# Output projection of two row tiles moved into the last steps of attention

**Trace summary.** One profiled execution on the slowest core, in us unless ns is written; L12 is line 12 of the kernel. 1 busy time (PEld: TensorE's weight loads), 2 busy tenths in 40 slices (PEclk: granted clock), 3 DMA queues, 4 the chain that ended last, 5 costly groups with the idle time before them and its releaser, 6 DMA issues.

```text
span 1236.6 us, 27106 instructions; the slowest of 8 cores (1233.8 to 1236.6 us)
## 1 busy us (share of the span) xinstructions
PE 1156.5 (94%) x11298; PEld 641.0 (52%) x11298; DVE 747.2 (60%) x1607; ACT 984.7 (80%) x1219; POOL 178.7 (14%) x357
## 2 busy tenths in 40 slices
PE   3889989999999999999996999879999999999997
PEld 2566656656566565666654444433444444444443
DVE  7876443332434334343431689996888888888843
ACT  3449999999999999999999478887777777777720
POOL 4520010010100000000010344340111111111110
PEclk9999999999999999999999999999999999999999
DMA  9942543343533312111129664447333333443211
GB/s 260 276 149 55 102 71 58 58 86 61 92 57 70 65 32 52 27 32 27 33 50 171 225 199 155 147 127 161 110 109 112 110 111 112 128 128 111 77 68 69
DMA packets 62870, 128.00 MB, mean 104 GB/s; under 512 B 9238, under 2 KB 26134, under 8 KB 62108
## 3 DMA queue, kind: packets, MB, share of 16 engines
q1 hardware_dynamic: 53900, 101.10, 27.3%
q0 software_dynamic: 8848, 25.17, 13.0%
HBM read 117.84 MB, written 25.17 MB: 116 GB/s over the span
## 4 chain that ended last, share of the span: by engine, by line
PE 74%; DVE 12%; ACT 8%; DMA 3%; POOL 1%; issue 1%; SPq 0%; DVEq 0%; POOLq 0%; ACTq 0%
PE pW L898 18%; PE pF L825 14%; PE pjb L310 12%; PE S L403 9%; PE acc L456 9%; PE pjb L342 8%; ACT P L419 6%; DMA xst<-x_full 2%; DVE x L701 2%; PE pja L310 1%; DVE bst L229 1%; DVE bst L230 1%; DVE g L869 1%; DVE g L863 1%; DMA W<-wqkv 1%
## 5 line engine op out<-in xcount | busy, mean ns | idle before, releaser
L419 ACT ACTIVATE P<-S,biasT 128x1024 bf16<-128x1024 f32 (+1 forms) x576 | 563.0, 1083 | 21.2 <-PE S L403 19.5
L825 PE MATMUL pF<-xl2T,w1s 128*128 128x512 bf16 x1024 | 260.1, 383 | 11.2 <-ACT cu L840 11.2
L898 PE MATMUL pW<-w2s,hq 128*128 128x512 bf16 x1024 | 253.2, 380 | 3.0 <-ACT pW L923 3.0
L456 PEld LDWEIGHTS acc<-V,P 128*128 128x128 bf16 x4352 | 162.6, 97 | 53.0 <-DVE ctx L474 10.9
L403 PE MATMUL S<-Q,K 64*128 64x512 bf16 (+3 forms) x1280 | 174.9, 350 | 14.7 <-ACT P L419 12.8
L456 PE MATMUL acc<-V,P 128*128 128x66 bf16 x4352 | 180.0, 193 | 3.7 <-DVE ctx L474 2.0
L310 PE MATMUL pjb<-xlT,W 128*128 128x512 bf16 x648 | 167.1, 382 | 2.1 <-DVE kst L320 0.8
L825 PEld LDWEIGHTS pF<-xl2T,w1s 128*128 128x128 bf16 x1024 | 100.0, 99 | 132.3 <-ACT cu L840 13.2
L898 PEld LDWEIGHTS pW<-w2s,hq 128*128 128x128 bf16 x1024 | 100.2, 98 | 124.4 <-issue 4.0
L320 DVE CAST kst<-pjb 128x512 bf16<-128x512 f32 x81 | 56.0, 691 | 132.6 <-PE pjb L310 128.8
L840 ACT ACTIVATE cu<-pF,b1s 128x512 int32<-128x512 f32 x128 | 87.7, 685 | 58.7 <-PE pF L825 58.7
(11 more groups left out here) (80 smaller groups left out, 1079.8 us busy)
## 6 DMA issues: line engine op xcount, KB each, us to landing
w1s<-w1bf SPq DMA_DIRECT2D x128, 256.0 KB, 3.1
xst<-x_full SPq DMA_DIRECT2D x32, 512.0 KB, 10.1
K<-kst SPq DMA_DIRECT2D x128, 64.0 KB, 2.0
Q<-kst SPq DMA_DIRECT2D x128, 64.0 KB, 2.3
w1bf<-w POOLq DMA_DIRECT2D x32, 256.0 KB, 3.8
w2s<-w POOLq DMA_DIRECT2D x8, 1024.0 KB, 21.1
x<-x_full SPq DMA_DIRECT2D x16, 512.0 KB, 4.4
x2scr<-x SPq DMA_DIRECT2D x16, 512.0 KB, 3.0
```

What stands on the lines that cost most here:

```text
L419: t = put("scalar", lambda io: io.activation(out=P3[:, :, c0:512], in_=S[s][:].rearrange("p (o c) -> p o c", o=2)[:, :, c0:512], func=AF.E ...
L456: io.matmul(acc[:, q * 66:(q + 1) * 66], P[p][:, at:at + 128], zv[:, o, j, hh, :], start=st, stop=sp, skip_group_check=True),
L825: t = put("tensor", lambda io, c=c: io.matmul(pF[b][:], w1s[n % 4][:, c * 128:(c + 1) * 128], xl2T3[g][:, c, :], start=(c == 0), stop=(c = ...
L898: t = put("tensor", lambda io, ft=ft, hf=hf: io.matmul(pO[b][:, hf * 512:(hf + 1) * 512], slot_of(g, ft, tl), w2s[:, ft * 1024 + hf * 512: ...
```

**Old kernel.**

- time, median of 3 runs: 1239.48 us (1239.38 to 1240.03)
- profiled execution: time, span: 1238.13 us, 1236.6 us
- spans of the 8 cores: 1233.8 to 1236.6 us
- TensorE matmul busy: 1156.5 us (94%)
- ScalarE busy: 984.7 us (80%)
- VectorE busy: 747.2 us (60%)
- GpSimd busy: 178.7 us (14%)
- chain that ended last: TensorE 74%, VectorE 12%, ScalarE 8%, DMA 3%, GpSimd 1%

**Computes.**

```python
x = x + _layernorm(_L0_attn_ref(_layernorm(x, axis=-1), L0_attn_Wq, L0_attn_Wk, L0_attn_Wv, L0_attn_Wo, L0_attn_bo), axis=-1)
x = x + _layernorm(_L0_ffn_ref(_layernorm(x, axis=-1), L0_ffn_w1, L0_ffn_b1, L0_ffn_w2, L0_ffn_b2), axis=-1)
# attention, 16 heads of 64, n = 4096, d = 1024
scores = jnp.einsum('bhqd,bhkd->bhqk', q, k) - slopes[:, None, None] * dist
attn = jax.nn.softmax(jnp.where(causal, -jnp.inf, scores) / math.sqrt(HD), axis=-1)
ctx = jnp.einsum('bhqk,bhkd->bhqd', attn, v)
ctx = ctx.transpose(0, 2, 1, 3).reshape(b, n, d)
return ctx @ Wo + bo
```

**Patch.** Row tiles 0 and 1 get a generator, `c_early`, which runs one piece per pass of the attention loop after the last projection piece. The context is transposed into the projections' PSUM bank and copied out by VectorE; the projection is done in two halves of 512 columns, each in that one bank and each copied by VectorE to SBUF (`sume`); statistics and x2 read that copy. The loads of x for tiles 0 to 3 are issued when the projections end. The stretch of row tiles after attention starts at tile 2. `c_sta` and `c_x2` are as before except for the tile that they read.

```diff
+        EARLY = 2
+        def c_early(j):
+            t = None
+            for c in range(8):
+                t = put("tensor", lambda io, c=c: io.transpose(
+                    pjT[:, c * 128:(c + 1) * 128], ctx[:, j * D + c * 128:j * D + (c + 1) * 128], ident[:]),
+                    after=[ctx_t[HP - 1, 1, 0], pjs["free"][0]] if c == 0 else (), inc=(c == 7))
+            C[j, "left"] = t
+            yield
+            t = put("vector", lambda io: io.tensor_copy(out=ctxTe[j][:], in_=pjT[:]),
+                    after=[t, proj_end], inc=True)
+            pjs["free"][0] = C[j, "ct"] = t
+            yield
+            for hf in range(2):
+                sl = slice(hf * 512, (hf + 1) * 512)
+                for c in range(8):
+                    put("tensor", lambda io, c=c, hf=hf: io.matmul(
+                        pj_b[:], ctxTe[j][:, c * 128:(c + 1) * 128],
+                        wos[:, c * 1024 + hf * 512:c * 1024 + (hf + 1) * 512],
+                        start=(c == 0), stop=False),
+                        after=[C[j, "ct"], pjs["free"][0], t_wo] if c == 0 else ())
+                    if c == 3:
+                        yield
+                t = put("tensor", lambda io, sl=sl: io.matmul(
+                    pj_b[:], ones[:], borow[:, sl], start=False, stop=True), after=[t_brow], inc=True)
+                yield
+                pjs["free"][0] = C[j, "a"] = put("vector", lambda io, sl=sl: io.tensor_copy(
+                    out=sume[j][:, sl], in_=pj_b[:]), after=[t, proj_end], inc=True)
+                if hf == 1:
+                    C[j, "sum"] = sume[j]
+                    c_sta(j)
+                yield
+            c_x2(j)
...
+            if first_tiles:
+                next(first_tiles, None)
...
             if rest == 0 and t_w2 is None:
                 proj_end = ("t", cnt["t"])
+                first_tiles = itertools.chain(*(c_early(j) for j in range(EARLY)))
+                x2free = [[proj_end]] * 4
+                for j in range(4):
+                    c_load(j)
...
+        for _ in first_tiles:
+            pass
         t_att = att_end[HP - 1]
         t_ctx = ("v", cnt["v"])
...
-            if 0 <= n - 1 < NP:
+            if EARLY <= n - 1 < NP:
                 c_x2(n - 1)
+                pWfree[(n - 1) % 2] = C[n - 1, "read"]
                 yield
...
-        for j in range(4):
-            c_load(j)
-        c0(0)
-
-        for n in range(7):
+        c0(EARLY)
+
+        for n in range(EARLY, 7):
             for _ in c_parts(n):
                 pass
```

More of the change, by code:

```diff
@@ L159, in build_nc @@
     ctxT = [sb(f"ctxT{i}", 1024, BF16, R3 + (70 + 2 * i) * K) for i in range(2)]
+    ctxTe = [sb(f"ctxTe{i}", 1024, BF16, r + 2 * i * K) for i in range(2)]
+    sume = [sb(f"sume{i}", D, F32, r + (4 + 4 * i) * K) for i in range(2)]
     xl2 = [sb(f"xl2_{i}", D, BF16, R3 + (74 + 2 * i) * K) for i in range(2)]
@@ L186, in build_nc @@
         st_b.close()
+        st_e = contextlib.ExitStack()
+        pjT = ps(st_e, "pjT", 1024, BF16)
+        st_e.close()
         st_c = contextlib.ExitStack()
@@ L391, in build_nc @@
         put_at = lambda g, j: 128 if j == 4 * g + 3 else max(0, j - 4 * g) * 128
-        p_t, qk_t = {}, {}
+        p_t, qk_t, ctx_t = {}, {}, {}
         def qk(i):
@@ L477, in av @@
                 after=[tz], inc=True)
+            ctx_t[hp, hh, g] = accfree[0]
         units = {hp: proj_units(hp) for hp in range(HP)}
@@ L545, in build_nc, with c_load, c_sta @@
         t_b1 = t_bl
+        C = {}
+        t_x2s = {}
+        x2free = [None] * 4
+        EARLY = 2
+        def c_load(j):
+            C[j, "x"] = dma("sync", x2[j % 4][:], x_d[2 * j * 128:(2 * j + 1) * 128, :], f"xi{j % 4}",
+                            x2free[j % 4])
+        def c_sta(j):
+            k, tk = stats((C[j, "sum"][:, 0:512], C[j, "sum"][:, 512:1024]), [C[j, "a"]])
+            C[j, "k"] = k
+            C[j, "r"] = stats2(k, tk)
+            t = put("gpsimd", lambda io: io.tensor_scalar(
+                out=rs[k][:, 2:3], in0=mv[k][:, 0:1], scalar1=-1.0, scalar2=None, op0=ALU.mult), inc=True)
+            C[j, "nm"] = put("gpsimd", lambda io: io.tensor_tensor(
+                out=nmx[:, j:j + 1], in0=rs[k][:, 2:3], in1=rs[k][:, 0:1], op=ALU.mult), after=[t], inc=True)
@@ new lines, in c_x2 @@
+        def c_x2(j):
+            b, k = j % 4, C[j, "k"]
+            t = None
+            for hf in range(2):
+                sl = slice(hf * 512, (hf + 1) * 512)
+                t = put("vector", lambda io, sl=sl: io.scalar_tensor_tensor(
+                    out=x2[b][:, sl], in0=C[j, "sum"][:, sl], scalar=rs[k][:, 0:1], in1=x2[b][:, sl],
+                    op0=ALU.mult, op1=ALU.add), after=[C[j, "x"], C[j, "r"]], inc=True)
+            C[j, "read"] = t
+            slot_free[k] = [t, C[j, "nm"]]
+            t_x2s[j] = dma("sync", x2_d[j * 128:(j + 1) * 128, :], x2[b][:], f"xs{b}", [t])
+            k2, tk = stats((x2[b][:, 0:512], x2[b][:, 512:1024]), [t])
+            C[j, "k2"] = k2
+            C[j, "r2"] = stats2(k2, tk, neg=True)
@@ L565, in build_nc @@
         rest = sum(n for _, n, _ in todo)
-        t_w2 = None
+        t_w2, first_tiles = None, None
         until = len(steps) - 38
@@ L641, in build_nc @@
         ctxTfree, xl2free = [t_ctx, t_ctx], [t_ctx, t_ctx]
-        x2free = [[proj_end]] * 4
-        C = {}
-        t_x2s = {}
         t_x2T = {}
@@ L655, in c_transpose @@
             return u, tm
-        def c_load(j):
-            C[j, "x"] = dma("sync", x2[j % 4][:], x_d[2 * j * 128:(2 * j + 1) * 128, :], f"xi{j % 4}",
-                            x2free[j % 4])
         def c0(j):
@@ L683, in c_wo @@
             ctxTfree[b] = t
[L684 to L709, removed]
+            C[j, "a"], C[j, "sum"] = t, pW[w]
         def c_xl(j):
```

**Estimate beforehand.** ScalarE was taken to bound the last attention steps, and a VectorE and GpSimd chain of 5.54 us per tile the stretch behind. Sum: 1239.5 - 11.1 + 1 = 1229.4 us, range 1226.4 to 1233.8.

**After the run.** Change in run time: -0.92%.

The kernel took 1228.43 us (median) against 1239.52 us before on the same chip; the ratio is 0.9908, 95% interval 0.9894 to 0.9921, so 0.8 to 1.1% faster. In one of the four executions of the kernel after, as now and then in those of every kernel here, one die ran at a lower granted clock (1275.83 us), and the ratios leave such executions out.

The account below looks back on a forecast made before the run.

Parts of the forecast that it names:

- 2 x 5.54 = 11.1: Row-tile stretch after attention: starting at tile 2 moves everything behind up by two tiles of 5.54 us, 11.1 us.
- attention has room: Last attention steps: 9.4 us of added TensorE work nearly fits about 11 us idle; VectorE is mostly idle there.
- the charge of 1 us for a longer attention: End of attention: the second tile's x2 comes just before the last masks, so 1 us is added.
- three score buffers: Attention loop: pieces of 0.9 to 1.1 us overrun a pass, but these leave ScalarE about two steps in hand.
- feared collision of the second tile's x2 with the last masks: End of attention: x2 and statistics of tile 1, estimated 4.4 us, delay the last masks.
- the first x2 still starts about 9.5 us after attention: Head of the stretch: tile 2 takes tile 0's place, its x2 starting about 9.5 us after attention ends.
- the shift is kept: Behind the stretch: VectorE is full, 59.48 of 60 us, its work unchanged, so the gain stays.
- The strongest way to slower: Attention: no slack usable, 9.4 us TensorE work plus tile 1's delay of masks add 13.8, giving 1242.2 us; slower 0.03.

**Why the prediction was right.**

Forecast were 1229.4 us (1226.4 to 1233.8) and faster; measured were 1228.43 us, a ratio of 0.9908 (0.9894 to 0.9921).

**The main cause.** After attention six row tiles used to pass, one by one, through a turn of VectorE and GpSimd of 5.54 us before the feed-forward matmuls could start. The change takes two tiles out of it: x2 of the sixth tile comes 26.13 us after the end of attention in place of 37.25, 11.12 us earlier (11.17 on the mean of the eight cores), which is the whole gain of 11.09 us. The prediction took 2 x 5.54 = 11.1 from the trace of before. Two runs confirm the turn as the unit: with one tile moved instead of two the ratio to the kernel before was 0.9953 (0.9936 to 0.9970), half the gain; and with only the transposes and projections of the two tiles moved, their statistics and x2 left behind, their x2 were still 5.54 us apart and the kernel gained 9.05 us (7.1 to 11.0) and not the whole: the start was earlier, the turn no shorter. So what sets the pace there is VectorE and GpSimd, not the projection on TensorE.

**That attention has room** was right, and the charge of 1 us for a longer attention was the mis-sized term: the last 40 exponentials took 39.08 us against 39.01, 0.07 us. The prediction gave 9.4 us of TensorE work to about 18 loop passes with 0.61 us idle in each and relied on three score buffers where a piece was longer than one gap; no run had fewer buffers, so that they carried it is argued, not shown. With the two tiles' work added to attention and done again afterwards, so that only its cost was left, the ratio was 0.9999 (0.9989 to 1.0010). The feared collision of the second tile's x2 with the last masks did not happen: that x2 began at 672.50, its statistics ended at about 675.5, and the first of those masks waited for ScalarE until 676.66. 11.1 - 0.07 gives 1239.5 - 11.0 = 1228.5, the measured time; that it agrees to 0.1 us is luck, since the gain is known only to 9.8 to 13.1 us.

**That the first x2 still starts about 9.5 us after attention** held on the slowest cores, 9.40 against 9.55 us. On most of the others it is longer, in both kernels alike: 9.40 to 10.95 us after and 9.45 to 11.05 before, means 10.16 and 10.33, so it nearly drops out of the difference. The load of x hardly counted: in the kernel before x2 of tile 0 began at 688.53, its load having landed at 688.43, and GpSimd's reciprocal root for it ended only at 688.37. With nothing but the loads of x moved to the end of the projections the ratio was 0.9998 (0.9986 to 1.0009), so the early loads give none of the gain by themselves.

**That the shift is kept** held: VectorE was busy 59.48 of 60 us later in both kernels with the same work, and the mark at the end of that stage moved from 837.97 to 828.03 us.

**The strongest way to slower**, 9.4 us of matmuls and 4.4 us of x2 and statistics all lengthening attention, did not come about in any run: the 40 exponentials took 39.01 to 39.10 us on every core of all six kernels.

**What to carry to other kernels.**

Where a stretch is a chain with a fixed turn per tile, what a tile is worth is the turn between two starts of the same instruction in the chain of waits, not the busy time of any engine in it; moving all of a tile's links out saved the whole turn here, moving only those of an engine off the chain saved the lead-in alone. Idle gaps of TensorE were filled here with pieces of up to about 1.1 us, longer than one gap of 0.61, with three score buffers ahead of ScalarE and the work in sum below the gaps; how few buffers would do was not tried. Doing the moved work in the new place without taking it out of the old one is a clean test of whether it is free there.

**What was not expected of the hardware.**

The time from the end of attention to the first x2 is not a constant: it differs from core to core of one execution, by 1.2 to 1.6 us in each of the five kernels that project the first tile of the stretch after attention. In microseconds from the end of attention, over the eight cores of each profiled execution:

| kernel | first x2 (mean) | sixth tile's x2 (mean) |
|---|---|---|
| before | 9.45 to 11.05 (10.33) | 37.15 to 38.75 (38.04) |
| after | 9.40 to 10.95 (10.16) | 26.13 to 27.65 (26.87) |
| loads of x alone moved | 9.40 to 10.99 (10.16) | 37.10 to 38.69 (37.87) |
| work done twice | 9.43 to 10.87 (10.13) | 37.12 to 38.60 (37.85) |
| one tile moved | 9.48 to 10.70 (10.10) | 31.68 to 32.92 (32.31) |
| projections alone moved | 2.45 on all (2.45) | 30.15 to 30.21 (30.18) |

It goes with TensorE's granted clock, which is at half there and comes back at different times. In the first five kernels, over the 5 us that begin 2 us after the end of attention, the cores with a mean clock of 0.82 to 0.88 had their first x2 after 9.40 to 9.55 us, those with 0.54 to 0.57 after 10.85 to 11.05. Windows of 1 us (columns: length, busy us and count of PE, PEld, DVE, ACT, POOL, granted clock, DMA, GB/s), first of the kernel before:

```profile
678.00:679.00 1.00, 0.00 (x0) 0.00 (x0) 0.86 (x4) 0.00 (x0) 0.00 (x0) 0.94 1.08 205
679.00:680.00 1.00, 0.97 (x10) 0.98 (x11) 0.00 (x0) 0.00 (x0) 0.00 (x0) 0.50 1.13 213
...
683.00:684.00 1.00, 1.00 (x7) 0.46 (x5) 0.00 (x0) 0.00 (x0) 0.00 (x0) 1.00 1.06 406
```

and of the kernel with one tile moved:

```profile
676.00:677.00 1.00, 1.00 (x23) 1.00 (x21) 0.29 (x1) 1.00 (x3) 0.00 (x0) 0.50 1.10 170
...
685.00:686.00 1.00, 1.00 (x4) 0.37 (x3) 0.00 (x0) 0.00 (x0) 0.00 (x0) 0.50 0.88 203
686.00:687.00 1.00, 1.00 (x5) 0.39 (x4) 0.00 (x0) 0.00 (x0) 0.00 (x0) 0.94 1.11 234
```

In the kernel before TensorE stood idle while VectorE did the last masks and the last context, the clock fell to 0.50 and was back at 1.00 at 683; with one tile moved it was at 0.50 already at 676 and stayed there until about 686, and the first tile's sixteen projection matmuls, 4.08 us before, took 5.05 us (for the fifteen that the trace has). The Trainium skill, page "TensorE: Matmul & The Clock Gate", Part 1, says that "the default state is throttled, and activity releases the throttle", and lists two states, 1.2 and 2.4 GHz; the 0.50 and 1.00 of these windows agree with the two, and the values between, such as 0.94, stand where the clock changes inside the window. This spread of up to 1.6 us from core to core lies on the path of every kernel here but the one whose first two projections were done early: its first x2 came 2.45 us after attention on every core, and on its slowest core the first projection in the stretch, though it took 5.68 us, delayed nothing. So a time from the end of attention that is taken from one core carries this spread; the means of eight cores give the turn back, 11.17 us for two tiles and 5.73 us for one.
